# Query, key and value projections streamed among the attention steps, and the attention output turned by VectorE block transposes and transfers

### What is the reference?

```python
q, k, v = x @ w_q + b_q, x @ w_k + b_k, x @ w_v + b_v        # split in 16 heads of 16
scores = jnp.einsum('bhsd,bhtd->bhst', q, k) * 0.25
scores = jnp.where(causal, -jnp.inf, scores)
out = jnp.einsum('bhst,bhtd->bhsd', softmax(scores), v)      # heads side by side again
x = layernorm(x + out @ w_o + b_o)
shared_out = swiglu(x, sw1, sw2, sw3)
topk_probs, topk_idx = top_k(sigmoid(x @ router_w.T + routing_bias), 1)
switched = sum over e of where(topk_idx == e, topk_probs, 0) * swiglu(x, ew1[e], ew2[e], ew3[e])
x = layernorm(x + (0.5 * shared_out + switched) / (0.5 + topk_probs))
```

### What does the change do?

- Batches 0 and 1 are projected before the quads, batch 2 takes the place that batch 7 had, in steps 0 to 13 of the quads. Batches 3 to 7 are cut in eight items each (two turns, four of q and k, two of v), one batch in 24 steps (four quads). All items use bank 7.
- The order of the first transfers changes: biases and x of batches 1 and 2 ahead of the rest, and x of batches 4 to 7 during the quads. The stacks of quad 0 are loaded after batch 0 is stored.
- The output of a quad isn't turned by TensorE. VectorE turns it in 32x32 blocks (128 x 512 elements), takes the reciprocal of the denominators, GpSimd multiplies, VectorE turns back, and four transfers (`place_out`) put the heads into `res`, which now holds the output with channels on partitions.
- The residual pipeline therefore has no turn ahead of the projection with `w_o`; ScalarE reads `res` in its place, and GpSimd makes the low part that VectorE made.
- The split of the shared expert's weights is done by GpSimd in pieces among the tiles of the residual pipeline, where it was one stretch ahead of it, and these weights are loaded at quad 23 where they were loaded from quad 4.

The diff, cut to its core:

```diff
...
         v_ext = [carve(QH * S // 4).rearrange("p (n h d) -> p n h d", n=NT, h=QH) for _ in range(2)]
-        assert place[0] <= WORK
-        place[0] = WORK
-        wqkv = carve(KD * 3 * D)
         wqkv_hi = carve_r("wqkv_hi", KD * 3 * D)[:]
         wqkv_lo = carve_r("wqkv_lo", KD * 3 * D)[:]
         wo = carve(KD * D)
         bv = carve(D)
+        assert place[0] <= WORK
+        place[0] = WORK
+        wqkv = carve(KD * 3 * D)
         place[0] = WORK
...
         UNITS = U * QUADS
         S_LAG, M_TURN, V_LAG = 2 * U, U + 1, 2 * U - 2
         S_DONE = {1: 0, 3: 1, 4: 2, 5: 3}
-        PV_STEPS = ((S_LAG + 5, 0, 0, S), (S_LAG + 6, 1, P, S),
+        PV_STEPS = ((S_LAG + 4, 0, 0, S), (S_LAG + 6, 1, P, S),
                     (S_LAG + 8, 2, 2 * P, S), (S_LAG + 8, 3, 3 * P, S))
-        O_COPY, O_TURN, O_KEEP = S_LAG + 9, S_LAG + 9, S_LAG + 11
-        STEPS = UNITS + O_KEEP - U + 1
+        O_COPY, O_SPLIT, O_DEN, O_SCALE, O_BACK = (S_LAG + n for n in (9, 10, 11, 12, 14))
+        STEPS = UNITS + O_BACK - U + 1
         def m_slot(s):
             return 2 * (2 * s % 3 if s >= S_LAG else s % 2)
             return s - lag if 0 <= s - lag < RT else None
+        LATE = 2
+        LATE_BANKS = (4, 5, 6, 4, 5, 6)
+        LATE_STEPS = (0, 2, 4, 6, 8, 13)
+        ITEM_STEPS, ITEM_PERIOD = (3, 5, 9, 11, 15, 17, 21, 23), 4 * U
+        ITEM_BANK, SHARED_AT = 7, 23
+        item_steps = {U + step + ITEM_PERIOD * (b - LATE - 1): (b, i) for b in range(LATE + 1, B)
+                      for i, step in enumerate(ITEM_STEPS)}
+        assert len(ITEM_STEPS) == KD + 4 + 2
         def batches(turn, project):
-            turn(0)
-            turn(1)
-            for b in range(B - 1):
+            for b in range(LATE):
+                turn(b)
+            for b in range(LATE):
                 project(b)
-                if b + 2 < B:
+                if b + 2 <= LATE:
                     turn(b + 2)
-        LATE = B - 1
-        LATE_BANKS = (4, 5, 6, 4, 5, 6)
+        def xT_of(b):
+            return xT[b % 2 if b <= LATE else 1]
+        def xT_free(b):
+            return 2 * (b - 1) if b <= LATE + 1 else 2 * b
         def late_piece(s):
-            return s // 2 if s % 2 == 0 and s // 2 < len(LATE_BANKS) else None
+            return LATE_STEPS.index(s) if s in LATE_STEPS else None
+        def item_at(s):
+            return item_steps.get(s)
+        def made_by(g, b, i):
+            step = U + ITEM_STEPS[i] + ITEM_PERIOD * (b - LATE - 1)
+            return g == -(-(step + 2 - M_TURN - 1) // U)
...
-            for dst, src in ((bqk[:], b_qk), (bv, b_v), (bo[:], b_o), (br[:], b_r),
-                             (wo, w_o.rearrange("p k n -> p (k n)")), (wr[:], w_r)):
+            for dst, src in ((bqk[:], b_qk), (bv, b_v)):
+                sp.dma_start(dst, src).then_inc(bias_in, 16)
+            load_x(1)
+            load_x(2)
+            for dst, src in ((bo[:], b_o), (br[:], b_r), (wo, w_o.rearrange("p k n -> p (k n)")), (wr[:], w_r)):
                 sp.dma_start(dst, src).then_inc(consts_in, 16)
-            for b in range(1, B):
-                load_x(b)
-            def store_batch(b):
-                for m in range(4):
+            load_x(3)
...
             for m in range(4):
                 sp.wait_ge(parts_stored[m], 16)
-            for g in range(NQ - 1):
-                load_stack(g)
+            load_stack(0)
+            store_parts(1, range(4))
+            load_stack(1)
+            load_stack(2)
+            def place_out(g):
+                b, q = divmod(g, NQ)
+                sp.wait_ge(o_normed, g + 1)
+                for h in range(QH):
+                    to = q % 2 * HALF + h * DH
+                    sp.dma_start(res[to:to + DH, b * NT:(b + 1) * NT, q // 2 * P:(q // 2 + 1) * P],
+                                 o_norm[g % 2][32 * h:32 * h + DH].rearrange("d (t n) -> d t n", t=NT)
+                                 ).then_inc(att_in[b][g % 2], 16)
             sp.wait_ge(template_made, 2)
             for g in range(QUADS):
                 place_max(g)
-                if g == 1:
-                    store_batch(LATE)
+                if g == 0:
+                    store_parts(LATE, range(4))
+                for b in range(LATE + 1, B):
+                    store_parts(b, [m for m in range(4) if made_by(g, b, KD + m)])
+                    if b > LATE + 1 and made_by(g + 4, b, 0):
+                        load_x(b)
+                if g % 2 == 0:
+                    fill(g // 2)
+                if g >= 3:
+                    place_out(g - 3)
                 n = g + NQ - 1
                 if n < QUADS:
...
                     pool.tensor_tensor(idle[:], zeros[:, 0:1], zeros[:, 0:1], ALU.add)
                     diagonal = probs[j][:, :, 0:P]
                     pool.affine_select(diagonal, diagonal, [[0, QH], [1, P]], ALU.is_ge, 0.0, 0, -1).then_inc(masked, 1)
+                if (g := quad_at(s, O_SCALE)) is not None:
+                    pool.wait_ge(den_turned, g + 1)
+                    rows = o_rows.rearrange("p (n r) -> p n r", r=32)[:, :, 0:DH]
+                    pool.tensor_tensor(rows, rows, rden[:].unsqueeze(2).broadcast_to([P, S // 32, DH]), ALU.mult
+                                       ).then_inc(o_scaled, 1)
                 if (g := quad_at(s, U - 1)) is not None:
...
                     pool.wait_ge(m_step, g + 1)
                     pool.tensor_tensor(split[:, :, 1], nm, split[:, :, 0].bitcast(F32), ALU.subtract).then_inc(m_split, 1)
-            rounds(step)
-            split_set(0)
+            def residual(at):
+                if (T := at(LOW_LAG)) is not None:
+                    pool.wait_ge(attT_copied, T + 1)
+                    pool.tensor_tensor(attT_lo[T % RING], res[:, T, 0:D].rearrange("p (k n) -> p k n", k=KD),
+                                       attT_hi[T % RING].bitcast(F32), ALU.subtract).then_inc(attT_low, 1)
+            rounds(step, residual)
+            def split_shared(i):
+                a, b = (n * SLOT // CUTS for n in (i % CUTS, i % CUTS + 1))
+                high, low = w_split[:, a:b], w_split[:, SLOT + a:SLOT + b]
+                if i == 0:
+                    pool.wait_ge(shared_in, 16 * CUTS)
+                    pool.wait_ge(o_normed, QUADS)
+                    for n in range(2):
+                        pool.wait_ge(att_in[B - 1][n], 16 * QH * NQ // 2)
+                if i == CUTS:
+                    pool.wait_ge(split_step, 1)
+                if i < CUTS:
+                    some = pool.tensor_tensor(high, raw_shared[:, a:b], zeros[:, 0:1].broadcast_to([P, b - a]), ALU.add)
+                else:
+                    some = pool.tensor_tensor(low, raw_shared[:, a:b], high.bitcast(F32), ALU.subtract)
+                if i == CUTS - 1:
+                    some.then_inc(split_step, 1)
+                if i == 2 * CUTS - 1:
+                    some.then_inc(split_done, 1)
+            def rest(at):
+                residual(at)
+                if (T := at(LOW_LAG)) is not None and T >= LOGIT_LAG:
+                    n = TT - LOGIT_LAG
+                    for i in range((T - LOGIT_LAG) * 2 * CUTS // n, (T - LOGIT_LAG + 1) * 2 * CUTS // n):
+                        split_shared(i)
+            tile_rounds(rest)
...
-                    act.activation(attT_hi[T % RING], ps[:, T % 2, 0:D].rearrange("p (k n) -> p k n", k=KD), ACT.Copy
+                    for i in range(2):
+                        act.wait_ge(att_in[T // NT][i], 16 * QH * NQ // 2)
+                    wait(act, out_projected, T - RING + 1)
+                    act.activation(attT_hi[T % RING], res[:, T, 0:D].rearrange("p (k n) -> p k n", k=KD), ACT.Copy
                                    ).then_inc(attT_copied, 1)
                 if (T := at(NORM_LAG)) is not None:
...
+                    act.wait_ge(m_turned, g + 1)
+                    wait(act, m_placed, 32 * g)
+                    act.activation(m_rows[:], ps[0:NPART * QH * NT, 7, 0:P], ACT.Copy).then_inc(m_copied, 1)
                 if (n := late_piece(s)) is not None and n < 4:
                     high_part(LATE, n, LATE_BANKS[n])
-                if (g := quad_at(s, M_TURN + 1)) is not None:
-                    act.wait_ge(m_turned, g + 1)
-                    wait(act, m_placed, 32 * g)
-                    act.activation(m_rows[:], ps[0:NPART * QH * NT, 7, 0:P], ACT.Copy).then_inc(m_copied, 1)
+                if item := item_at(s):
+                    b, i = item
+                    if i < KD:
+                        high_rows(b, i, ITEM_BANK)
+                    elif i < KD + 4:
+                        high_part(b, i - KD, ITEM_BANK)
                 if (g := quad_at(s, O_COPY)) is not None:
                     act.wait_ge(pv_done, NT * (g + 1))
-                    wait(act, o_turned, g)
+                    wait(act, o_split, g)
                     act.activation(o_sb, ps[:, 6], ACT.Copy).then_inc(o_copied, 1)
...
```

(129 more changed lines are left out.)

71 lines of the change are left out of this document (42 added, 29 removed).

### What did one profiled run look like?

The page is one execution under the profiler, slowest core; times in us unless marked ns, Lnnn a source line. Parts: engine busy times, 40 slices in busy tenths (PEclk is TensorE's granted clock), DMA queues, the critical chain, the costliest instruction groups (busy, mean ns, idle before and its releaser), DMA issues.

```text
span 943.7 us, 19295 instructions
## 1 busy us (share of the span) xinstructions
PE 869.0 (92%) x6867; PEld 683.5 (72%) x6867; DVE 571.4 (61%) x1120; ACT 522.1 (55%) x786; POOL 417.7 (44%) x632
## 2 busy tenths in 40 slices
PE   6997998989898999889897999999899999999993
PEld 5895654454545454469885888888799999999992
DVE  3774766677776767559655456444356566566552
ACT  3441365666666666778732333333267777777761
POOL 4320244443433444482005758311558177079751
PEclk9997799999999999999798999999999999999997
DMA  9567454544343434200001233101531332211420
GB/s 323 201 246 189 146 150 136 162 119 129 110 127 102 132 109 114 81 2 2 1 1 64 98 112 133 53 23 39 168 136 45 131 128 99 77 45 42 138 97 12
DMA packets 55706, 99.70 MB, mean 106 GB/s; under 512 B 9661, under 2 KB 34494, under 8 KB 54720
## 3 DMA queue, kind: packets, MB, share of 16 engines
q1 hardware_dynamic: 49072, 68.01, 23.6%
q0 software_dynamic: 6544, 30.45, 9.2%
HBM read 58.51 MB, written 40.18 MB: 105 GB/s over the span
## 4 chain that ended last, share of the span: by engine, by line
PE 83%; DVE 11%; DMA 2%; issue 1%; ACT 1%; SPq 0%; POOL 0%; POOLq 0%; DVEq 0%; ACTq 0%
PE ps L1345 15%; PE ps L1277 12%; PE ps L1216 9%; PE ps L1172 6%; PE ps L1202 5%; PE ps L1073 5%; DVE negmax L879 4%; DVE negmax L881 4%; PE ps L1355 3%; PE ps L1356 3%; PE ps L1330 3%; PE ps L1358 2%; PE ps L1126 2%; PE ps L1231 2%; PE ps L1081 2%; PE ps L1301 2%
## 5 line engine op out<-in xcount | busy, mean ns | idle before, releaser
L718 ACT ACTIVATE arena<-ps 128x1024 f32<-128x1024 f32 (+1 forms) x192 | 169.0, 881 | 116.1 <-PE ps L1202 113.0
L879 DVE TENSOR_REDUCE negmax<-ps 128x2 f32<-128x768 f32 (+1 forms) x128 | 137.0, 1090 | 77.4 <-PE ps L1177 77.3
L1345 PE MATMUL ps<-w_split,xh 128*128 x456 | 124.8, 382 | 0.2 <-issue 0.2
L1202 PE MATMUL ps<-q_st,k_st 50*128 50x256 f32 (+3 forms) x512 | 92.5, 386 | 26.7 <-DVE negmax L881 17.8
L1277 PE MATMUL ps<-sx_hi,w_split 128*128 128x512 f32 x320 | 102.4, 402 | 9.9 <-DVE sx_lo L966 9.9
L1172 PE MATMUL ps<-k_st,q_st 48*128 48x256 f32 (+3 forms) x512 | 101.3, 402 | 6.3 <-DMA k_st<-qk_parts 6.2
L1172 PEld LDWEIGHTS ps<-k_st,q_st 48*128 48x128 f32 x512 | 54.0, 190 | 67.2 <-issue 62.5
L572 POOL TENSOR_TENSOR idle<-zeros 128x1 f32<-128x1 f32 x128 | 24.6, 192 | 172.9 <-ACT arena L718 172.5
L1345 PEld LDWEIGHTS ps<-w_split,xh 128*128 128x128 f32 x456 | 82.4, 188 | 13.1 <-issue 0.7
L1216 PE MATMUL ps<-arena 128*32 128x512 f32 (+3 forms) x1024 | 89.8, 446 | 0.0
L574 POOL TENSOR_SCALAR_AFFINE_SELECT arena<-arena 128x512 f32<-128x512 f32 x128 | 81.2, 634 | 0.3 <-issue 0.2
(11 more groups left out here) (179 smaller groups left out, 2093.6 us busy)
## 6 DMA issues: line engine op xcount, KB each, us to landing
qk_parts<-parts SPq DMA_DIRECT2D x32, 512.0 KB, 2.8
raw<-in_w_sets POOLq DMA_DIRECT2D x7, 2176.0 KB, 9.2
q_st<-qk_parts SPq DMA_DIRECT2D x64, 128.0 KB, 2.5
k_st<-qk_parts SPq DMA_DIRECT2D x64, 128.0 KB, 2.8
arena<-rows_rest SPq DMA_DIRECT2D x38, 129.0 KB, 2.1
arena<-rows_in SPq DMA_DIRECT2D x38, 128.0 KB, 2.5
arena<-in_x SPq DMA_DIRECT2D x8, 512.0 KB, 7.7
q_st<-qk_parts SPq DMA_DIRECT2D x64, 64.0 KB, 2.6
```

What stands on the lines that cost most here:

```text
L718: act.activation(dst, ps[:, s_slot(s):s_slot(s) + 2, 0:n * w], ACT.Exp, scale=SCALE).then_inc(exped, 1)
L879: v.tensor_reduce(nm[:, :, r, i:i + 1], src, AX_X, ALU.max, negate=True).then_inc(max_found, 1)
L1202: mm = pe.matmul(ps[:, s_slot(s) + f, r * w:(r + 1) * w], k_st[q][rows, r0 + r, j * P:(j + 1) * P], q_st[q][rows, r0 + r, j * P:S], start= ...
L1345: mm = pe.matmul(up_banks[:, a:b], xp[:, k], w_split[:, bass.ds(at + low + k * UP + a, b - a)], start=k == 0 and i == 0, stop=k == KD - 1 ...
```

### What were the times without the change?

| | |
|---|---|
| time, median of 3 runs | 944.5 us (941.9 to 944.55) |
| profiled execution, its own time | 945.64 us |
| its span | 943.7 us |
| granted TensorE clock, mean | 0.973 |
| PE busy (matmul) | 869.0 us, 92% |
| PEld busy (weight load) | 683.5 us, 72% |
| DVE (VectorE) busy | 571.4 us, 61% |
| ACT (ScalarE) busy | 522.1 us, 55% |
| POOL (GpSimd) busy | 417.7 us, 44% |
| chain that ended last, by engine | PE 83%, DVE 11%, DMA 2%, issue 1%, ACT 1% |

### Faster or slower?

The edit saved 1.6% of the run time.

| | before | changed |
|---|---|---|
| time, median | 944.5 us (941.9 to 946.6, 4 runs) | 929.6 us (926.5 to 930.5, 4 runs) |
| ratio | 1 | 0.984, 95% interval 0.980 to 0.987 |
| profiled execution, its span | 945.6, 943.7 us | 930.3, 928.5 us |
| granted TensorE clock, mean | 0.973 | 0.976 |

What follows compares the result with a forecast made beforehand. TensorE was taken to bound both the projections and the quads. The terms -51 + 27 - 2 - 5 + 3 sum to -28 us, giving 916 us, between 897 and 935 us, with a 0.90 chance of faster by over 0.3%.

Steps and rivals of the forecast that it cites:

- The start, -51 us: Ahead of the quads: five batches (46 us) leave and a stall shortens, so the first quad starts at about 33 us, 51 us earlier.
- The loaded quads, +27 us: In some 20 quads with items: 10.9 us each where a quad took 9.57 us, +1.3 us each, +27 us in all.
- a slower start: In the first quads: transfers crowd and slow their start, about +3 us.
- Item-free quads, -2 us: In the twelve quads without items: they gain or lose little, -2 us in all.
- The residual tiles, -5 us: In the residual tiles: the turn leaves TensorE, but busy VectorE and ScalarE allow only about -5 us of it.
- The way to a slower end: Items, turns and reductions queue on VectorE and TensorE: all 32 quads 11.3 us, +55 us, kernel near 953 us; slower: chance 0.07.

### Why was the prediction right, and which term was off?

**The main cause.** The quads themselves became cheaper: without items (the pieces of a later batch's projections that the change puts among the quads) a quad takes 8.87 us at full clock where it took 9.57. Two parts of the change do this. Making the four TensorE turns beside the new way of the outputs brought a quad from 8.87 to 9.25 us, so their leaving is worth 0.38 us; putting the first product with v back by a step brought the changed kernel's item-free quads from 8.9 to 9.4 us, so in that kernel the step is worth about 0.5 us. The two needn't add up to 0.70: with the step put back a block turn of VectorE (0.70 us) stood on the chain of waits, which the kernel before doesn't have. With the new outputs alone and the batches projected ahead of the quads as before, the kernel took 930.9 us in the one of its nine executions that kept the clock (mean 0.974), against 929.6 us with the streaming: the whole measured gain is there without a single streamed batch. It is a single execution, but the profile of another agrees, with 8.87 us a quad as long as the clock was full.

**What the streaming gives.** In time at full clock, next to nothing. It starts quad 0 at 34.5 us where it was 89.8 us with the new outputs alone (-55 us). It pays 45.7 instead of 39.2 us in quads 0 to 3, and 200.4 instead of 17 x 8.87 = 150.8 us in quads 4 to 20 (+56 us). What differed between the two kernels is the clock. Without the streaming eight of nine executions had mean clocks of 0.787 to 0.919 and took 970 to 1072 us, and the two of them that were profiled ran long stretches at half clock, 13.58 us for each quad; the four executions of the changed kernel had mean clocks of 0.976 to 0.983. Streaming doesn't keep the clock by itself: with one of three passes in the items three of four executions had 0.913 to 0.945, and with the product a step later all five had 0.894 to 0.921. So of the two halves of the change the outputs make the 15 us, and in the executions on record they could be had only with the streaming; why, is open.

**What held by its mechanism, and what didn't.** The prediction summed both halves and gave neither its share. Its terms can be read in two ways. If the output turns save 0.65 us in each of 20 loaded quads, 2 us in the others and 5 us in the tiles, the outputs have 20 us and the streaming 8; if they save in every quad only what it gave to those without items, 2 us for twelve, the outputs have 10 us and the streaming 18. So it left 8 to 18 of its 28 us to the streaming, which gave about 1 us (929.6 against 930.9 us), and 10 to 20 us to the outputs, which gave about 14 (930.9 against 944.5 us). The direction and the range held because the outputs pay by themselves. The misses of the terms hardly cancel: 12 us too much hope in the loaded and first quads and 4 us in the residual tiles, against 3 us too little in the quads without items, so the result stands near the slow end of the range of 897 to 935 us.

**The start, -51 us.** Right: -50.6 us, 46 us of five batches and about 6 us from stacks that no longer wait behind the stores of all batches, less 2 us by which the projections start later.

**The loaded quads, +27 us.** This is the term that was off. It took 10.9 us for a quad with items, 10.3 us of TensorE's work and 0.6 us of waits; they average 11.8 us, 10.8 us of work and 1.0 us of waits. Quads 4 to 20 alone cost 37.8 us more than before, with another 4.1 us in the first four, where the prediction had 3 us for a slower start. Two things were missed. First, the work: six matmuls of q and k that stand alone between others take about 1.6 us, where they took 1.37 us in the long row ahead of the quads (24 in 5.47 us), the items of a batch are 10.3 us of TensorE's time and not 9.2, and a quad without its output turns still holds 8.2 us and not 8.0. All of it counts: with two thirds of the items' matmuls left out, four loaded quads fell from 47.2 to 41.6 us, exactly what TensorE's busy time lost. Second, the waits: the prediction let them shrink from 1.0 to 0.6 us a quad, and named VectorE's queue as a danger without pricing it. All items share one bank, and VectorE read it behind an output turn and a reduction, so that TensorE stood still 0.75 us in front of the second item of a quad, 2.2 us for each batch. With VectorE's part of the item moved to the start of its step these waits went, and the kernel took 914.6 us, 0.967 of the time before. That number is close to the predicted 916 us, but it belongs to another kernel.

**Item-free quads, -2 us.** Ten of them, quads 21 to 30, gave -4.6 us, for the reasons above: 7 us at 0.70 us each, less about 2 us in quad 23, where GpSimd issued loads of weights ahead of its part of the output and the clock fell for 3.4 us. I had seen the turns leave but took most of it back for VectorE's block turns. They came in for a division of 0.43 us, two of 0.70 us each, and are not on the chain of waits of an item-free quad of the changed kernel; in a loaded quad one of them does stand ahead of the item's low part.

**The residual tiles, -5 us.** Only -1.4 us for the stage. The turn left TensorE, but a tile took 1.52 us where it had taken 1.60, which is 2.6 us over 32 tiles. The starts of the projection with `w_o`, 16 tiles apart before and 12 tiles apart in the changed kernel (chains of waits):

```profile
424.53 0.71 PE ps L1126 x6
...
450.16 0.71 PE ps L1126 x6
...
415.62 0.81 PE ps L1232 x6
...
433.85 0.91 PE ps L1232 x6
```

GpSimd took over the low part (0.69 us a tile) and the split of the weights (16 pieces of 1.1 to 1.4 us) and was busy 20.9 of 25 us, where it had been busy 4.5 in the same window. The chain leaves TensorE for GpSimd from 436.9 to 441.4 us, where the low parts of the tiles stand behind two pieces of the split, and TensorE waited 4.0 us in the whole stage for low parts. It was still busy 24.16 of 25.00 us, so that GpSimd bounds this stage isn't shown; nothing was run on it.

**The way to a slower end.** The prediction's danger was 11.3 us for all 32 quads. Loaded quads of more than that came true, and without making the kernel slower, since the quads without items stayed short.

### What carries over to other kernels?

Work that is moved from a stage that an engine fills into a loop that the same engine nearly fills can be paid in full, as here: look for the waits in the loop that would really cover it, and price the buffer it shares and the queue of the engine that empties it. The position of one instruction in an engine's order can be worth more than the work that was removed: a step of the v product was worth 0.5 us in a quad without items and 1.1 us in a loaded one at full clock; the kernel with it put back was 77 us longer, but much of that is a clock at half for 123 us and in many short stretches, and how much isn't separated. And a kernel that gets leaner on TensorE should be judged by the granted clock of many executions, not by its best time.

### What was not expected of the hardware?

The half clock can last while TensorE is busy throughout. With the new outputs alone, in quads with neither items nor output turns, TensorE was busy 300.00 of 300.00 us at a granted clock of 0.50 (1.2 GHz) and wasn't given 2.4 GHz back, while the same quads at full clock, once they had it, kept it for some twenty quads with TensorE busy 171.54 of 190.50 us. The Trainium skill, page "TensorE: Matmul & The Clock Gate", section "What's actually happening", says that "the default state is throttled, and activity releases the throttle". By that sentence the stretch at half clock should have ended early; if activity means the busy time that a profile shows, this trace disagrees, and the measurement decides.

What went before the falls: three of them, in the changed kernel, with the outputs alone and with the product a step later, came at quad 23, and one, with one pass in the items, at quad 27; the kernel with the product a step later had many short falls before it as well. All came within 2 us of a wait of TensorE, but not of the same one. With the outputs alone and with one pass it waited for a stack (1.84 and 1.39 us; the first landed 5.4 us after its issue); in the changed kernel and with the product a step later it waited for a reduction (0.72 and 0.74 us), in the changed kernel because GpSimd was issuing loads of the shared expert's weights. A wait is not enough: with the four turns added TensorE waited 0.74 us at quad 23, and with VectorE's part of the item first 0.98 us at 300 us, and the clock stayed full; in the latter kernel it was full from 17 to 430 us.

How long the falls lasted differs more than what went before them. In the changed kernel the clock was back after 3.4 us (304.0 to 307.4 us), in the other three it stayed half for 75 to 123 us. Another fall came in the first quads, in both kernels of the comparison too, and was over there within 10 to 14 us; with the outputs alone it lasted 406 us in one profiled execution and 7 us in the other, with the four turns added 48 us. What gives the clock back stays open. Streaming with the outputs still turned by TensorE was not tried either, since items and turns both need bank 7.
